# Two inverse streams in their own buffers, the norm of x in place, and an instruction order by the remaining path

**Profiler page.** The page is one execution under the profiler, slowest core; times in us unless marked ns, Lnnn a source line. Parts: engine busy times, 40 slices in busy tenths (PEclk is TensorE's granted clock), DMA queues, the critical chain, the costliest instruction groups (busy, mean ns, idle before and its releaser), DMA issues.

```text
span 822.5 us, 17847 instructions; the slowest of 8 cores (809.5 to 822.5 us)
## 1 busy us (share of the span) xinstructions
PE 721.5 (88%) x5888; PEld 478.8 (58%) x5888; DVE 614.6 (75%) x1555; ACT 415.5 (51%) x899; POOL 191.8 (23%) x167
## 2 busy tenths in 40 slices
PE   3779978799988887888989989889999889989996
PEld 1234466677776665676767767667767655434432
DVE  3534774688787887886888887789887789976875
ACT  1122425766574744665665647667555555422222
POOL 0000001134205612551341133034133223210100
PEclk9899988999999999999999999999999999999999
DMA  8989959754615252343635421421326859298853
GB/s 239 321 238 327 275 184 249 189 73 91 80 33 111 45 90 83 61 72 53 104 52 69 55 60 53 67 82 45 69 38 144 153 119 192 53 229 188 220 169 141
DMA packets 121486, 105.14 MB, mean 128 GB/s; under 512 B 68926, under 2 KB 102261, under 8 KB 121014
## 3 DMA queue, kind: packets, MB, share of 16 engines
q1 hardware_dynamic: 98150, 89.29, 43.1%
q0 software_dynamic: 20944, 10.53, 11.3%
q10 hardware_dynamic: 2304, 4.20, 1.5%
HBM read 79.38 MB, written 18.89 MB: 119 GB/s over the span
## 4 chain that ended last, share of the span: by engine, by line
PE 55%; DMA 15%; DVE 12%; issue 8%; ACT 5%; SPq 2%; POOL 2%; DVEq 0%; ACTq 0%; POOLq 0%
PE ps L907 13%; PE ps L953 7%; PE ps L1534 6%; PE ps L1588 5%; DMA z_k<-wmod 4%; DMA kst<-w 4%; PE ps L1306 2%; PE ps L676 2%; DMA w1t_sb<-wv 2%; DVE S L1425 2%; PE ps L1270 2%; DMA h<-xn 2%; PE ps L1396 1%; PE ps L1417 1%; PE ps L1129 1%
## 5 line engine op out<-in xcount | busy, mean ns | idle before, releaser
L907 PE MATMUL ps<-h,wq_sb 128*128 128x256 bf16 x512 | 69.7, 284 | 2.3 <-ACT wq_sb L524 2.1
L907 PE MATMUL ps<-h,wk_sb 128*128 128x256 bf16 x512 | 69.2, 279 | 0.4 <-ACT kst L966 0.4
L907 PE MATMUL ps<-h,wv_sb 128*128 128x256 bf16 x512 | 69.2, 275 | 0.1
L1588 PE MATMUL ps<-wq_sb,h 128*128 128x512 bf16 x256 | 60.7, 380 | 0.0
L1534 PE MATMUL ps<-wk_sb,ofm 128*128 128x512 bf16 x256 | 58.6, 379 | 2.1 <-DMA ofm<-o_d 2.1
L1248 POOL TENSOR_TENSOR eb<-vtm 128x1024 bf16<-128x1024 bf16 x16 | 34.1, 2128 | 111.7 <-ACT vtm L370 93.2
L1254 POOL TENSOR_SCALAR vbs<-vtm,gt 128x256 bf16<-128x256 bf16 x64 | 60.0, 949 | 0.0
L907 PEld LDWEIGHTS ps<-h,wq_sb 128*128 128x128 bf16 x512 | 50.9, 102 | 13.2 <-issue 3.9
L907 PEld LDWEIGHTS ps<-h,wk_sb 128*128 128x128 bf16 x512 | 49.4, 100 | 9.1 <-issue 1.1
L907 PEld LDWEIGHTS ps<-h,wv_sb 128*128 128x128 bf16 x512 | 49.1, 98 | 8.7 <-issue 0.5
L1093 DVE TENSOR_TENSOR E<-Qc,cb_sb 128x512 bf16<-128x512 bf16 x96 | 44.5, 463 | 10.6 <-DVE Qc L1144 0.9
(11 more groups left out here) (243 smaller groups left out, 1858.7 us busy)
## 6 DMA issues: line engine op xcount, KB each, us to landing
xs<-x SPq DMA_DIRECT2D x16, 512.0 KB, 6.8
mst<-wmod POOLq DMA_DIRECT2D x16, 512.0 KB, 7.4
xf<-x SPq DMA_DIRECT2D x16, 512.0 KB, 5.6
out<-xf SPq DMA_DIRECT2D x16, 512.0 KB, 2.7
w1t_sb<-wk SPq DMA_DIRECT2D x8, 512.0 KB, 10.2
w1t_sb<-wq SPq DMA_DIRECT2D x8, 512.0 KB, 7.1
w1t_sb<-wv SPq DMA_DIRECT2D x8, 512.0 KB, 6.7
o_d<-ob ACTq DMA_DIRECT2D x16, 256.0 KB, 2.8
```

Source lines behind the costliest of these rows:

```text
L907: (lambda e, g=g: e.matmul(bk[:, 256 * i:256 * (i + 1)], wt[:, 2048 * p + 256 * g + 128 * i:2048 * p + 256 * g + 128 * (i + 1)], hv[:, 256 ...
L1588: (lambda e, g=g: e.matmul(bk[:, :], h2[n % 3][:, 128 * g:128 * (g + 1)], wq_sb[:, 1024 * g + 512 * half:1024 * g + 512 * half + 512], sta ...
```

**Timings so far.**

| what | value |
|---|---|
| median of 3 runs | 823.68 us (821.15 to 824.53) |
| the profiled execution | 824.18 us, span of its slowest core 822.5 us |
| TensorE (PE) busy | 721.5 us, 88% of the span |
| VectorE (DVE) busy | 614.6 us, 75% |
| ScalarE (ACT) busy | 415.5 us, 51% |
| GpSimd (POOL) busy | 191.8 us, 23% |
| chain that ended last | PE 55%, DMA 15%, DVE 12%, issue 8%, ACT 5% |
| granted TensorE clock, cores 0 to 7 | 0.971 to 0.981 of full |

**Reference program.**

```python
mod = (silu(c) @ wmod).reshape(8, 6, 1, -1)      # sa, ca, ga, sb, cb, gb
h = layernorm(x) * (1 + ca) + sa
q, k, v = (silu(causal_dwconv(h @ W, conv)) for each)   # 4 taps
beta = sigmoid(h @ Wb)
q, k = l2norm(q), l2norm(k)
# delta rule, chunk by chunk
T = inv(eye + tril((k * beta) @ k.T, -1))
u = T @ (v * beta); w = T @ (k * beta)
u = u - w @ S;  o = q @ S + tril(q @ k.T) @ u;  S = S + k.T @ u
local_mix = p0 * v + p1 * causal_dwconv(v, 3 taps) + p2 * causal_dwconv(v, 31 taps)
o = rms_norm(g * o + (1 - g) * local_mix)
x = x + ga * (o @ Wo)
h = layernorm(x) * (1 + cb) + sb
x = x + gb * tanh(((h @ W1) @ W2) @ W3 + bias)
```

**Change tried.** The inverse becomes two generators, one for even and one for odd chunks, each with its own `Ab`, `Lb`, `E` and `NN`; `cmp` and `Qc` are now parts of `NN`. The normalized x is written as bf16 over the first half of its own f32 buffer, always by ScalarE, and x of a later block is loaded after the transposes of the block before it. The scaled values `vbs` have one buffer instead of two. Output and feed-forward share at most three PSUM banks. The order is laid out three times: the first time by the old key (without the slip-in rule), and from each layout the longest modelled way of dependencies from each step to the end (`tails`) is taken; in the next layout, among the steps of one engine that could start by the time the first could, the one with the longest way is picked. Only the third layout emits instructions.

```diff
-    SLACK = 150.0
+    SLACK = 0.0
...
+    def tails_of(self):
+        tail = [0.0] * len(self.links)
+        out = {}
+        for i in range(len(self.links) - 1, -1, -1):
+            which, work, after = self.links[i]
+            tail[i] += work
+            out[which] = tail[i]
+            for j in after:
+                tail[j] = max(tail[j], tail[i] + self.HOP)
+        return out
...
-                ready.append((start - step.first, len(ready), s, name, start))
-            if ready:
-                best = min(ready)
-                for other in ready:
-                    if other[3] == best[3] and other[4] + other[2][1].opts[other[3]][1] < best[4] + self.SLACK:
-                        if best[4] > self.q[best[3]].at + self.SLACK:
-                            best = other
-                            break
+                ready.append((start, len(ready), s, name))
...
+    def pick(self, ready):
+        if self.tails is None:
+            return min(ready, key=lambda r: (r[0] - r[2][1].first, r[1]))
+        first = min(ready)
+        near = [r for r in ready if r[3] == first[3] and r[0] <= max(first[0], self.q[first[3]].at) + self.SLACK]
+        return max(near, key=lambda r: (self.tails.get((r[2][2], r[2][3]), 0.0), -r[1]))
...
-        vbs = [sb("vbs%d" % i, 1024) for i in range(2)]
+        vbs = sb("vbs", 1024)
...
+        inv_bufs = [[sb("%s%d" % (name, i), cols) for name, cols in
+                     (("Ab", 512), ("Lb", 512), ("E", 1024), ("NN", 1024))] for i in range(2)]
...
-            xn = [A("xn%d" % i, 1024) for i in range(2)]
+            xn = [b[:].bitcast(BF16)[:, 0:1024] for b in xs]
...
+            tails = None
+            for turn in range(2):
+                tails = layout(None, None, tails).tails_of()
+            prog = layout(target, handle, tails)
...
+            ring_o = Share(banks, 3)
...
-                    fr = [(yield Need(("x_used", n - 2)))]
+                    fr = yield Need(("xn_used", n // 2 - 1))
...
-                        u = yield either([t, tn] + trd, [lambda e, i=i: e.tensor_scalar(
-                            xn[i][:], xs[i][:], s[:, 24 + 2 * i:25 + 2 * i], s[:, 30 + i:31 + i], ALU.subtract, ALU.mult)], 830,
-                            [lambda e, i=i: e.activation(xn[i][:], xs[i][:], AF.Identity, bias=s[:, 32 + i:33 + i],
-                                                         scale=s[:, 30 + i:31 + i])], 1240)
+                        u = yield st("scalar", [t, tn], [lambda e, i=i: e.activation(
+                            xn[i], xs[i][:], AF.Identity, bias=s[:, 32 + i:33 + i], scale=s[:, 30 + i:31 + i])], 1240)
...
-            def inverse():
+            def inverse(odd):
...
+                Ab, Lb, E, NN = inv_bufs[odd]
+                Qc, cmp = NN[:, 0:128], NN[:, 128:384]
...
-                for n in range(NC):
+                for n in range(odd, NC, 2):
...
-                    t2 = yield evac([n2], NN[:, 512:1024], n2.banks[0], 512, 800)
+                    t2 = yield evac([n2, dt], NN[:, 512:1024], n2.banks[0], 512, 800)
-                    t1 = yield evac([n1], NN[:, 0:512], n1.banks[0], 512, 800)
+                    t1 = yield evac([n1, dt], NN[:, 0:512], n1.banks[0], 512, 800)
...
-                    sv = [(yield Need(("x_tok", n - 2)))] if n >= 2 else []
+                    sv = [(yield Need(("x_tok", n - 1)))] if n >= 1 else []
...
-                            for g in range(8)], 8 * mmw(512), ring=ring)
+                            for g in range(8)], 8 * mmw(512), ring=ring_o)
```

More of the change, by code:

```diff
@@ L201, with __init__ @@
     PIPE = 160.0
-    SLACK = 150.0
-    def __init__(self, queues, target, e):
+    SLACK = 0.0
+    def __init__(self, queues, target, e, tails=None):
+        self.tails = tails
+        self.made = {}
+        self.links = []
         self.q = queues
@@ L223, in start_of, with put @@
         return t
-    def put(self, step, name, start):
+    def tails_of(self):
[8 more added lines that the diff above has]
+        return out
+    def put(self, step, name, start, which):
         emits, work = step.opts[name]
@@ L249, in put @@
             inc = 16
+        here = len(self.links)
+        self.links.append((which, work + (self.PIPE if name == "tensor" else 2000.0 + step.land if step.sem else 0.0),
+                           [self.made[tok.sem, tok.value] for tok in step.after]))
+        self.made[done.sem, done.value] = here
         if name == self.target:
@@ L263, in run @@
         live = []
-        for s in streams:
-            live.append([s, next(s)])
+        for i, s in enumerate(streams):
+            live.append([s, next(s), i, 0])
         while live:
-            best = None
             moved = False
@@ L289, in run @@
                 start = self.start_of(step, name)
-                ready.append((start - step.first, len(ready), s, name, start))
-            if ready:
-                best = min(ready)
-                for other in ready:
-                    if other[3] == best[3] and other[4] + other[2][1].opts[other[3]][1] < best[4] + self.SLACK:
-                        if best[4] > self.q[best[3]].at + self.SLACK:
-                            best = other
-                            break
-            if best is None:
+                ready.append((start, len(ready), s, name))
+            if not ready:
                 if moved:
@@ L303, in run @@
                 raise RuntimeError("streams wait for each other: %r" % [s[1] for s in live][:8])
-            _, _, s, name, start = best
-            tok = self.put(s[1], name, start)
+            best = self.pick(ready)
+            start, _, s, name = best
+            tok = self.put(s[1], name, start, (s[2], s[3]))
+            s[3] += 1
             try:
@@ L485, in weave, with layout @@
         def weave(target, handle):
+            tails = None
+            for turn in range(2):
+                tails = layout(None, None, tails).tails_of()
+            prog = layout(target, handle, tails)
+            outs = [prog.board[("out", n)] for n in range(NC - NXF, NC)]
+            if target == "sync":
+                for t in outs:
+                    handle.wait_ge(t.sem, t.value)
+        def layout(target, handle, tails):
             queues = {n: Queue(n, s) for n, s in eng_sem.items()}
-            prog = Program(queues, target, handle)
+            prog = Program(queues, target, handle, tails)
             post = prog.post
@@ L832, in ln @@
                         s[:, 32:34], s[:, 24:28:2], -1.0, s[:, 30:32], ALU.mult, ALU.mult)], 160)
-                    trd = []
-                    if b >= 1:
-                        trd = yield Need(("xn_used", b - 1))
                     ap = []
                     for i in range(2):
-                        u = yield either([t, tn] + trd, [lambda e, i=i: e.tensor_scalar(
-                            xn[i][:], xs[i][:], s[:, 24 + 2 * i:25 + 2 * i], s[:, 30 + i:31 + i], ALU.subtract, ALU.mult)], 830,
-                            [lambda e, i=i: e.activation(xn[i][:], xs[i][:], AF.Identity, bias=s[:, 32 + i:33 + i],
-                                                         scale=s[:, 30 + i:31 + i])], 1240)
-                        post("x_used", 2 * b + i, u)
+                        u = yield st("scalar", [t, tn], [lambda e, i=i: e.activation(
+                            xn[i], xs[i][:], AF.Identity, bias=s[:, 32 + i:33 + i], scale=s[:, 30 + i:31 + i])], 1240)
                         ap.append(u)
@@ L858, in ln @@
                         u = yield dma("sync", s_h[2 * (b % 2) + i], [ap[i]] + hfree, [lambda e, i=i: e.dma_start(
-                            hv.rearrange("p (g t) -> p g t", g=8)[:, :, 128 * i:128 * (i + 1)], xn[i][:], transpose=True)], 2.5e5)
+                            hv.rearrange("p (g t) -> p g t", g=8)[:, :, 128 * i:128 * (i + 1)], xn[i], transpose=True)], 2.5e5)
                         turned.append(u)
@@ L1075, in gates @@
                     post("sq_mm", b, sb_["last"])
-            def inverse():
+            def inverse(odd):
                 done = yield Need(("w123_mm",))
                 used = done
+                Ab, Lb, E, NN = inv_bufs[odd]
+                Qc, cmp = NN[:, 0:128], NN[:, 128:384]
                 hx = lambda t, h, j=0: t[:, 512 * j + 128 * h:512 * j + 128 * (h + 1)]
-                cv = cmp[:].rearrange("p (h r t) -> p h r t", h=4, r=2)
-                qv = Qc[:].rearrange("p (h t) -> p h t", h=4)
+                cv = cmp.rearrange("p (h r t) -> p h r t", h=4, r=2)
+                qv = Qc.rearrange("p (h t) -> p h t", h=4)
                 bc4 = lambda ap: ap.unsqueeze(1).broadcast_to([128, 4, 128])
@@ L1139, in inverse @@
                         if 0 < l < 4:
-                            t = yield evac([mm], cmp[:], bk[:, 0:256], 256, 800)
+                            t = yield evac([mm], cmp, bk[:, 0:256], 256, 800)
                         else:
@@ L1251, in vscaled @@
                     nb = yield Need(("nb", b))
```

(13 more changed lines are left out.)

**Predicted.** Between 200 and 650 us TensorE's in-order queue was taken to bound the program. Gains of 9, 8 and 5 us make 22, costs 2: 823.7 - 22 + 2, about 804 us, range 783 to 828.

**After the run.** The kernel now needs 5.5% less time.

The kernel after takes 777.23 and 777.88 us, the kernel before 822.85 us (median of 4, 821.15 to 824.53). The ratio is 0.945 (95% interval 0.9412 to 0.9487): 5.5% faster, some 45 us, where 2.4% had been forecast. 777.5 us lies under the range of 783 to 828.

What follows compares the result with a forecast made beforehand.

Steps and rivals of the forecast that it cites:

- Two sets of buffers fill the other's latencies: Inverse, 200 to 650 us: two buffer sets let one chain's work fill the other's latencies; 9 of 12.9 us credited with the order.
- 9 us of credit: Middle stretch: 9 of the 12.9 us that the inverse's matmuls (L1129) wait for cmp, E and lnst.
- The order puts the inverse and the recurrence ahead of projections: Order by the remaining path: inverse and recurrence go first, projections then fill holes; no size of its own.
- the prediction's 5 us at the end: Last 173 us: 5 of 13.7 idle us credited, since the final chunk's chain ends sooner.
- 9 and 8 in the middle: 200 to 650 us: 9 of 12.9 us of waits before the inverse's matmuls, 8 of the other 33.8 us idle.
- the 2 us charged: Costs: seven normalizations moved to ScalarE, x loaded later, GpSimd waiting on one buffer of scaled values; 2 us in all.
- Waits double and the single buffer stalls the recurrence: Queues stall at early modelled starts: the inverse's 12.9 us double, recurrence stalls, about 836 us; slower by over 0.5%: 0.19.

**Why the direction was right and the size wrong.**

**The main cause.** The kernel is 5.5% faster because of the new order: it never leaves an engine waiting for a preferred step while, by the model, another could start, and among those that can start it takes the one with the longest way to the end. This order put alone on the old kernel gave 0.960 of the time (0.9547 to 0.9652), about 33 of the 45 us. All the rest of the change under the old order gave 1.0009 (0.9984 to 1.0034), so the other 12 us or so take both. Both halves of the rule count. The changed kernel took 822 to 825 us with the old hand-set leads and engines held for them, 805.4 us with the leads as the key but no engine held, about 900 us with the longest way as the key but engines held up to 800 ns for it, and 777.5 with the longest way and no engine held.

**Where the time went.** The gain came while the projections ran. In the traces, the last projection matmul of a block comes every 71.1 us before the change (165 to 663 us over seven blocks) and every 66.0 us after it (158 to 620). What follows the last projection takes nearly as long as before: 159.9 us (822.5 less 662.6) and 155.7 us (775.7 less 620.0). An earlier start did not do it: with the old order and the rest of the change the first projection already stood at 102.2 us, as after (101.4; 110.4 before), but that lead was gone by the end of the first block (164.6 us against 165.1), and blocks came every 71.7 us.

**"Two sets of buffers fill the other's latencies": wrong as the source of the gain.** The prediction saw 16 inverses in one serial stream, 34.1 us for each, and gave 9 us of credit to two streams and order together for the waits ahead of their matmuls. Of these waits 4.4 of 12.9 us are left in the trace after, so the size of this term was nearly right, though 3.5 of the 12.9 us (for `lnst`) and the 4.4 left (for `gt`) name tiles that these matmuls don't read. But it was mostly the order that removed them: all waits of these matmuls from 200 to 650 us, short ones too, come to 14.6 us before, 10.6 with two streams and the rest of the change under the old order, 5.1 with the order alone (in a trace that lacks 61 of the 5,888 matmuls) and 4.4 with both. And two streams with the rest of the change under the old order left the time where it was (821.9 to 824.9 us): the serial inverse wasn't what paced the stage. The second stream is worth about 14 us with the new order, and what the profile shows of it lies behind the last projection, which stands at 620.3 us with one stream and at 620.0 with two: with one, the last inverse ends at 717.0 us instead of 699.4 and TensorE stands idle more (11.5 of 60 us from 620 to 680, instead of 3.8). Of those 11.5 us 7.3 are one wait of the output projection for a transfer, so the way from the second stream to its 14 us is in part open.

**"The order puts the inverse and the recurrence ahead of projections": for the inverse, the reverse of what happened.** The old leads did that. From the first matmul of a chunk's inverse to its last product, the traces give a mean of 20.1 us before the change and 38.8 us after (24.5 with two streams and the old order, 30.9 with one stream and the new one). With the leads as the key and no engine held it is 31.5 us, so part of the stretch comes from not holding and part from the longest way, which pushes inverse work back and lets projections of later blocks through. The last inverse ends 79.4 us after the last projection (699.4 less 620.0), where it had ended 8.3 us after it. That slow serial remainder is then covered by the output and feed-forward matmuls: the output projection overlaps the recurrence for 84 us instead of 30, and TensorE works 50.00 of 50 us from 650 to 700 and 60.00 of 60 from 700 to 760 us. For the same reason the prediction's 5 us at the end "since the final chunk's chain ends sooner" had the right size (7.0 us of idle time) for a wrong reason: that chain ends later. The Trainium skill's page "Perfetto Trace Analysis", section "Optimization Strategy", says that where the most-contended engine changes between a kernel's regimes, interleaving them may help. No run here shows that rule: TensorE is the busiest engine in the middle and at the end alike (403.33 of 450 and 159.28 of 173 us before).

**The step that mis-sized the sum.** The prediction took gains from idle time alone: 22 us, as 9 and 8 in the middle and 5 at the end. Idle time in fact fell by 18.5 in the middle (17 predicted), by 7.0 at the end (5) and by 6.0 in the first 200 us (0, since loads were taken to set the pace there). The first two groups were fair in size, though two streams had little part in them; the 2 us charged for the norm, the later loads of x and the single buffer were not seen. What was left out is mainly 15.5 us of TensorE's busy time, 721.5 to 706.0 for the same 5,888 matmuls, at a granted clock that was no higher (0.971 and 0.965). Of the 27 us that the sum falls short in the profiled runs (46.8 measured, 20 forecast) this is 15.5, the first 200 us 6.0, the middle and the end 3.5 and the costs 2. The prediction took TensorE's busy time as work that no order can shorten. It isn't constant, as rows of the kernel before show, in order of time:

```profile
342.67 1.04 PE L953 MATMUL ps<-z_q,cdiag 128*128 128x256 bf16 x8
343.55 0.60 PE L1440 MATMUL ps<-yu,att 128*128 128x256 bf16 x4
...
344.55 1.92 PE L953 MATMUL ps<-z_q,cdiag 128*128 128x256 bf16 x16 [0.18 <-ACT qst L966]
```

Four such matmuls take 0.60 us, eight 1.04 and sixteen 1.92, so each adds 0.11 us and every series has some 0.16 us on top (the profile models the end of a matmul), which overlaps the next series when that follows at once (the second starts 0.88 us after the first) and counts as busy when TensorE waits. A pause shorter than that is in no list of waits, and a longer one is listed 0.16 us too short. In the traces TensorE's matmuls form 177 unbroken busy stretches before the change and 64 after it. At 0.16 us each, 113 fewer make an estimated 18 us, which covers the whole 15.5: by this estimate what came off the busy time was idle time that the profile counts as busy. On the other cores whose traces hold all the matmuls it is the same, 170 to 175 stretches and 715 to 722 us before, 59 to 63 stretches and 693 to 698 us after. The Trainium skill's page "Perfetto Trace Analysis", section "Identifying the Most-Contended Engine", says that the matmuls' busy share tells badly how near TensorE is to its limit since matmuls are pipelined, and that the share of the peak rate and the weight loads' share are to be used instead. This case agrees: in a span 6% shorter with the same matmuls the loads' share rose from 58% to 63%, the matmuls' only from 88% to 91%.

**"Waits double and the single buffer stalls the recurrence", the rival that gave 836 us.** The change shows neither: the waits of the inverse's level matmuls fell, and no effect of the single buffer was measured, since one stream with the norm in place and one buffer (0.9625) and the order alone without them (0.9599) agree within their intervals. Of the danger named, a queue that stalls because a modelled start was early, the trace after has at most a small case, 3.1 us of waits of the output projection for its transfers. A deliberate hold is another matter: letting a step be picked up to 800 ns ahead of its start cost about 125 us.

**What stays open.** Of the two keys without a hold, the longest way gave 777.5 us and the hand-set leads 805.4; a key that uses neither, such as the earliest start alone, was not run, so the 32 us between them may be owed to the longest way or to leads that harm. How much of them comes from the projections' pace and how much from the covered remainder wasn't tried by itself either. In the profiled runs the last projection moves from 636.5 to 620.0 us and the rest shortens from 162.5 to 155.7.

**What to carry to other kernels.**

When every engine works through one fixed order, ask first of the rule that makes it whether it ever leaves an engine standing for a preferred step while another could start: here a hold of up to 800 ns cost about 125 us, and the old rule was bearable only because short steps slipped in (823 us, 909 without that). Among the steps that can start, favour by the remaining way and not by a hand-set lead for the chain that looks slowest: here the longest way gave 777.5 us and the leads 805.4, and the inverse's chain could run twice as long (38.8 us for 20.1) since a later stage had matmuls to cover it. Settle the order before buying buffers for a serial chain: here they paid some 14 us with the new order, and with the old one the whole change but its order gained nothing. And don't take a pipelined engine's busy time for a fixed floor.

**What the runs showed of the hardware that was not expected.**

The slowest core of the profiled run after had a low granted clock early on: 0.66 from 120 to 160 us, behind 60 us at 0.98 with TensorE busy for 54.68 of them (windows, columns: stretch, length, busy us of each engine, clock, DMA share, GB/s):

```profile
60.00:120.00 60.00, 54.68 (x348) 30.96 (x347) 37.83 (x155) 25.44 (x41) 0.70 (x1) 0.98 1.03 266
120.00:160.00 40.00, 38.80 (x245) 24.19 (x246) 21.16 (x61) 16.79 (x30) 3.55 (x3) 0.66 0.70 180
```

At the two levels of 2.4 and 1.2 GHz a mean of 0.66 is some 27 of these 40 us at the lower one. In the same 40 us core 3, at 0.91, was busy just as long and did 361 matmuls instead of 245:

```profile
120.00:160.00 40.00, 38.81 (x361) 28.27 (x359) 27.84 (x81) 23.27 (x42) 6.92 (x6) 0.91 0.72 196
```

It too had been nearly full in the 60 us ahead (56.98 us, at 0.96); why the clock of one core fell for so long and that of the other did not, no run here shows. From 100 to 180 us the cores' means lie between 0.83 (this core, span 775.7 us) and 0.94 (among others core 3, which has the shortest span, 760.5 us).
